# A second norm and half a mix moved to ScalarE, and attention's first rows loaded in halves

## The edit

In the recurrence layer, the second norm is applied by ScalarE (as scale and shift) and no longer by VectorE, at the head of ScalarE's turn. The mix `xk2` was a subtraction and a fused multiply-add on VectorE; ScalarE now scales the present token's half (`mix_now`), and one fused instruction on VectorE adds the past one's. GpSimd takes this norm's power before that of the layer's first norm.

In attention, the first sequence's rows are loaded in two halves of the tokens, 24 transfers of half the size, and its first eight units wait for the first half alone. Its two sets of maxima are sent from ScalarE's queue. Fills of the wide tiles change place on VectorE and GpSimd. The next layer's weights are loaded from ScalarE's queue, one by one, with the later ones, and no longer by SyncE between two sequences. Two small tiles make their areas larger by 256 and 128 bytes.

```diff
@@ sync (attention)
+        def spread_halves():
+            sp.wait_ge(rows_filled[0], FILLS)
+            for half in range(2):
+                for i, done in enumerate((part1_done, part2_done, part3_done)):
+                    for n, (parts, rows, terms) in enumerate(((q_parts[i], q_rows[0], TERMS_Q[i]),
+                                                              (k_parts[i], k_rows[0], TERMS_K[i]))):
+                        sp.wait_ge(done, n + 1)
+                        for r_ in terms:
+                            sp.dma_start(rows[r_:SPREAD * D:SPREAD, :, half_of(half)], parts[:, half_of(half)])\
+                              .then_inc((first_rows_loaded, rows_loaded)[half], 16)
...
-        spread(0)
+        spread_halves()
         spread(1)
-        send_max(0, 0)
         for b in range(SEQS):
-            send_max(b, 1)
+            if b >= 1:
+                send_max(b, 1)
             if b + 2 < SEQS:
                 spread(b + 2)
-            if b == 0:
-                sp.wait_ge(constants, constants_count)
-                load_next(sp)
@@ gpsimd (attention)
         fill_constants(pool)
+        norm_in.take_power(pool, 0)
         fill_q(pool, 0)
...
-        norm_in.take_power(pool, 0)
         fill_k(pool, 1)
...
-        third_part(1, 0)
-        third_part(1, 1)
         norm_in.take_power(pool, 2)
         fill_k(pool, 2)
         fill_q(pool, 2)
+        third_part(1, 0)
+        third_part(1, 1)
@@ scalar (attention); called behind move_max(0, 0), and in body(0) behind move_max(0, 1)
+        def send_first_max(half):
+            act.wait_ge(maxT_done, half + 1)
+            for i in range(3):
+                act.dma_start(q_rows[0][MAX_ROW + i:MAX_ROW + i + 1, :, half_of(half)],
+                              max_partsT[i * HEADS:(i + 1) * HEADS, half_of(half)]).then_inc(max_loaded, 16)
@@ tensor (attention)
-            if u == 0:
+            if b == 0 and u == 0:
+                pe.wait_ge(first_rows_loaded, ROWS)
+            if u == (HALF if b == 0 else 0):
                 pe.wait_ge(rows_loaded, ROWS * (b + 1))
...
-        move_max(0, 0)
         for u in range(HALF, UNITS):
             scores(0, u)
+            if u == HALF + 1:
+                move_max(0, 0)
@@ vector (attention)
-        fill_k(dve, 0)
         dve.wait_ge(x_first, X_LOAD)
         norm_in.take_moments(dve, 0, x_tile(0))
+        fill_k(dve, 0)
@@ recurrence layer
-    norm_1 = Norm(small, sem, "norm_1", minus_half, None)
+    norm_1 = NormOnAct(small, sem, "norm_1", minus_half, None, xhat2_done)
@@ gpsimd
+            if after >= 1:
+                norm_1.take_power(pool, b + 1)
             if after >= 3:
                 norm_x.take_power(pool, b + 3)
-            if after >= 1:
-                norm_1.take_power(pool, b + 1)
@@ scalar
+        def mix_now(b):
+            act.wait_ge(xn2T_done, 2 * b + 1)
+            if b >= 1:
+                act.wait_ge(mixed2, b)
+            act.activation(now2[:, :], xn2T[:, 1:1 + TOK], ACT.Copy, scale=w["ffn_mix_k"][:, :]).then_inc(xn2T_done, 1)
...
         def body(b):
             after = SEQS - 1 - b
+            norm_1.apply(act, b, lambda t: xhat2[:, t, :], lambda t: x1[:, t, :])
             if after >= 2:
                 first.apply_x(act, b + 2)
             if after == 1:
                 r.normalize(act, 0, first=True)
             move_x2T(b)
+            mix_now(b)
@@ vector
         def mix2(b):
-            dve.wait_ge(xn2T_done, b + 1)
-            dve.tensor_tensor(step2[:, :], xn2T[:, 1:1 + TOK], xn2T[:, 0:TOK], ALU.subtract)\
-               .then_inc(mixed2, 1)
-            dve.wait_ge(mixed2, 2 * b + 1)
-
-            dve.scalar_tensor_tensor(out=xk2[:, :], in0=step2[:, :], scalar=w["ffn_mix_k"][:, :],
-                                     in1=xn2T[:, 0:TOK], op0=ALU.mult, op1=ALU.add).then_inc(mixed2, 1)
+            dve.wait_ge(xn2T_done, 2 * b + 2)
+            dve.scalar_tensor_tensor(out=xk2[:, :], in0=xn2T[:, 0:TOK], scalar=past_share[:, :], in1=now2[:, :],
+                                     op0=ALU.mult, op1=ALU.add).then_inc(mixed2, 1)
...
-            norm_1.apply(dve, b, lambda t: xhat2[:, t, :], lambda t: x1[:, t, :], xhat2_done)
+        dve.tensor_scalar(past_share[:, :], w["ffn_mix_k"][:, :], -1.0, 1.0, ALU.mult, ALU.add).then_inc(decay_done, 1)
@@ weights
-        def load_next(queue):
-            load(queue, items_0f, weights_0f)
-
-        later = [(item, weights_1a) for item in items_1a] + [(item, weights_1f) for item in items_1f]
+        later = [(item, weights_0f) for item in items_0f] + [(item, weights_1a) for item in items_1a]
+        later += [(item, weights_1f) for item in items_1f]
```

More of the change, by code:

```diff
@@ L123, in attention_layer @@
                     weights_loaded, weights_count, constants, constants_count,
-                    fill_constants, load_first, load_next, later_loads, sw):
+                    fill_constants, load_first, later_loads, sw):
     HEADS, D = 16, 8
@@ L189, in attention_layer @@
     rows_loaded = sem("rows_loaded")
+    first_rows_loaded = sem("first_rows_loaded")
     v_done = sem("v_done")
@@ L395, in body @@
                     move_max(b, 1)
+                if b == 0 and u == 2:
+                    send_first_max(1)
                 if b + 2 < SEQS and u == 4:
@@ L439, in scalar @@
         move_max(0, 0)
+        send_first_max(0)
         apply_in(2)
@@ L1708, in rwkv_layer @@
     minus_first = small("minus_first", [C, 1])
+    past_share = small("past_share", [C, 1])
     diff = sb("diff", [C, TOK])
@@ L1722, in rwkv_layer @@
     xhat2 = late("xhat2", [P, TILES, C])
-    step2 = late("step2", [C, TOK])
+    now2 = late("now2", [C, TOK])
     xk2 = late("xk2", [C, TOK])
@@ L1814, in gpsimd @@
         before.last_add(pool)
+        norm_1.take_power(pool, 0)
         norm_x.take_power(pool, 2)
-        norm_1.take_power(pool, 0)
         for b in range(SEQS):
@@ L1909, in scalar @@
         first.scale_xs(act, 1)
-        act.wait_ge(decay_done, 3)
+        act.wait_ge(decay_done, 4)
         distance(0, 0)
@@ L1951, in project_gate @@
         def project_gate(b):
-            pe.wait_ge(xn2T_done, b + 1)
+            pe.wait_ge(xn2T_done, 2 * b + 1)
             for t in range(TILES):
@@ L1959, in ffn @@
         def ffn(b):
-            pe.wait_ge(mixed2, 2 * b + 2)
+            pe.wait_ge(mixed2, b + 1)
             if b == 0:
@@ L2133, in vector @@
         first.second_variance(dve, 1)
-        dve.wait_ge(decay_done, 2)
+        dve.wait_ge(decay_done, 3)
         scan_top(0)
@@ L2273, in sandwich_kernel @@
         free, end = -(-nc.sbuf_base // 32) * 32, nc.sbuf_usable_end // 32 * 32
-        middle, right = free + 62 * 1024, free + 103 * 1024
+        middle, right = free + 62 * 1024, free + 103 * 1024 + 256
         attention_area = Area(nc, free, end)
@@ L2289, in sandwich_kernel @@
         high2_done, low2_done = sem("high2_done"), sem("low2_done")
-        rwkv_small_area = Area(nc, kept_area.at, kept_area.at + 640)
-        kept_area.at += 640
+        rwkv_small_area = Area(nc, kept_area.at, kept_area.at + 768)
+        kept_area.at += 768
         relu_area = Area(nc, kept_area.at, end)
@@ L2312, in sandwich_kernel @@
                              w_qkv, w_proj, b_proj, weights_0a, 16 * len(items_0a), constants, 6, fill_constants,
-                             load_first, load_next, later_loads, sw)
+                             load_first, later_loads, sw)
         experts = swiglu_experts_layer(nc, sw_area, ctx, banks, x, added[1], minus_half, w0, sw, at, prepare_rwkv,
```

## The program it belongs to

```python
# attention: 16 heads of 8, blocks of 128 tokens
scores = einsum('bnqhd,bnkhd->bnhqk', q, k) / sqrt(8)
scores = where(tril, scores, -inf); scores -= max(scores)
e = exp(scores); p = e / (sum(e) + 1e-06)
out = einsum('bnhqk,bnkhd->bnqhd', p, v) @ W_proj + b_proj
...
# recurrence layer, for each sequence
x = x + (sr * wkv(time_decay, time_first, k, v)) @ Wo.T
xn2 = layer_norm(x, ln2_g, ln2_b)
xx2 = token_shift(xn2)
xk2 = xn2 * ffn_mix_k + xx2 * (1.0 - ffn_mix_k)
xr2 = xn2 * ffn_mix_r + xx2 * (1.0 - ffn_mix_r)
kf = square(relu(xk2 @ Wk_ffn.T))
x = x + sigmoid(xr2 @ Wr_ffn.T) * (kf @ Wv_ffn.T)
```

## Baseline

| | |
|---|---|
| median of three runs | 858.96 us |
| profiled execution | 857.16 us, span 855.4 us |
| busy: TensorE / VectorE / ScalarE / GpSimd | 81% / 79% / 55% / 54% |
| chain that ended last, by engine | PE 29%, DVE 29%, POOL 14%, issue 12%, ACT 6%, DMA 5%, SyncE's queue 4% |

### Profiler output for the unedited kernel

One profiled execution on the slowest core, in us unless ns is written; L12 is line 12 of the kernel. 1 busy time (PEld: TensorE's weight loads), 2 busy tenths in 40 slices (PEclk: granted clock), 3 DMA queues, 4 the chain that ended last, 5 costly groups with the idle time before them and its releaser, 6 DMA issues.

```text
span 855.4 us, 16093 instructions
## 1 busy us (share of the span) xinstructions
PE 696.1 (81%) x5728; PEld 518.6 (61%) x5728; DVE 676.6 (79%) x1802; ACT 471.4 (55%) x939; POOL 462.7 (54%) x487
## 2 busy tenths in 40 slices
PE   3676998898786778888857888887569999999994
PEld 1345776676565667776535555555357777877773
DVE  4466778786875697888788989988768998898974
ACT  4324455555455235434626666765356667877664
POOL 7334455555566356565654454553445566565554
PEclk9579899999999889999979999988789999999998
DMA  5416224742200112211100000000035335534450
GB/s 146 91 27 123 51 49 100 144 90 48 54 4 3 50 51 67 85 51 54 48 1 0 1 1 0 2 0 1 0 126 189 122 137 198 173 122 166 149 186 25
DMA packets 40640, 62.73 MB, mean 73 GB/s; under 512 B 7976, under 2 KB 32184, under 8 KB 37488
## 3 DMA queue, kind: packets, MB, share of 16 engines
q1 hardware_dynamic: 32816, 58.72, 23.9%
q10 hardware_dynamic: 7744, 2.99, 1.8%
HBM read 46.24 MB, written 2.47 MB: 57 GB/s over the span
## 4 chain that ended last, share of the span: by engine, by line
PE 29%; DVE 29%; POOL 14%; issue 12%; ACT 6%; DMA 5%; SPq 4%; POOLq 0%; ACTq 0%; DVEq 0%
PE bank L1465 5%; POOL re_weighed_low L1335 5%; DMA at_q_rows<-at_max_partsT 4%; PE bank L878 2%; DVE sw_gated L1176 2%; PE bank L879 2%; PE bank L880 2%; PE bank L480 2%; PE bank L511 2%; PE bank L485 2%; SPq L236 2%; PE bank L462 2%; DVE sw_hidden L1186 2%; PE bank L527 1%; DVE re_weighed_low L1331 1%
## 5 line engine op out<-in xcount | busy, mean ns | idle before, releaser
L279 POOL TENSOR_SCALAR_AFFINE_SELECT at_probs<-at_probs 128x512 f32<-128x512 f32 x128 | 81.0, 635 | 105.6 <-ACT at_probs L381 104.7
L619 DVE TENSOR_REDUCE at_neg_max<-bank 128x4 f32<-128x512 f32 x128 | 86.2, 686 | 60.8 <-PE bank L485 59.8
L1335 POOL TENSOR_TENSOR re_weighed_low<-re_weighed,re_weighed_high 128x512 fp32r<-128x512 f32 x64 | 86.2, 1347 | 84.0 <-ACT re_weighed_high L1398 73.9
L381 ACT ACTIVATE at_probs<-bank 128x512 f32<-128x512 f32 x128 | 75.8, 594 | 90.2 <-PE bank L511 90.0
L1524 DVE SCALAR_TENSOR_TENSOR re_weighed<-bank,b,re_coefs 128x512 f32<-128x512 f32 x120 | 87.7, 743 | 16.1 <-PE bank L880 13.7
L1398 ACT ACTIVATE re_weighed_high<-re_weighed 128x512 fp32r<-128x512 f32 x128 | 77.7, 627 | 19.2 <-DVE re_weighed L1524 9.9
L1393 ACT ACTIVATE re_weighed<-re_weighed 128x512 f32<-128x512 f32 x64 | 40.3, 629 | 46.4 <-DVE re_weighed L1524 46.4
L1027 POOL TENSOR_TENSOR sw_weighed<-sw_hidden,sw_coefs 128x512 f32<-128x512 f32 x32 | 41.1, 1284 | 45.0 <-DVE sw_hidden L1186 44.9
L480 PE MATMUL bank<-at_mask,ident_bf 128*128 128x512 bf16 x128 | 52.2, 407 | 11.5 <-DVE at_neg_max L619 7.8
L1331 DVE SCALAR_TENSOR_TENSOR re_weighed_low<-re_weighed,re_weighed_high 128x512 fp32r<-128x512 f32 x64 | 61.0, 953 | 0.0
L511 PE MATMUL bank<-at_q_rows,at_k_rows 128*128 128x128 bf16 x512 | 50.2, 223 | 11.6 <-DMA at_q_rows<-at_max_partsT 9.5
(11 more groups left out here) (302 smaller groups left out, 1970.3 us busy)
## 6 DMA issues: line engine op xcount, KB each, us to landing
re_coefs<-rer_coefs_kept SPq DMA_DIRECT2D x24, 1280.0 KB, 7.1
sw_coefs<-swr_coefs_kept SPq DMA_DIRECT2D x64, 128.0 KB, 2.9
at_q_rows<-at_q SPq DMA_DIRECT2D x48, 128.0 KB
at_k_rows<-at_k SPq DMA_DIRECT2D x48, 128.0 KB
out<-x_tokens SPq DMA_DIRECT2D x8, 256.0 KB, 2.5
w<-in_L_ffn_eW ACTq DMA_DIRECT2D x2, 960.0 KB
at_q_rows<-at_max_partsT SPq DMA_DIRECT2D x48, 8.0 KB, 2.4
x_tokens<-in_L_attn_x SPq DMA_DIRECT2D x1, 256.0 KB, 2.9
```

The costliest lines, as they stand in the source:

```text
L279: pool.affine_select(out=slot, in_=slot, compare_op=ALU.is_ge, fill=0.0, base=0, pattern=[[0, GROUP], [1, P]], channel_multiplier=-1)\
L381: act.activation(probs[:, n % PROBS, :], key_bank[u % 2][:, :], ACT.Exp, scale=SCALE)\
L619: dve.tensor_reduce(neg_max[:, t, g * GROUP:(g + 1) * GROUP], score_bank[u % 2][:, :].rearrange("p (j k) -> p j k", k=P), AX.X, ALU.max, n ...
L1335: low = engine.tensor_tensor(weighed_low[:, s, :], weighed[:, i % HIDDEN, :], weighed_high[:, s, :].bitcast(FP32), ALU.subtract)
```

## Timing with the edit

Slower: a run takes 1.3% more time than it did.

The changed kernel takes 868.83 us, the median of four runs (868.16 to 871.02), against 858.29 us before: the ratio is 1.013, 95% interval 1.0114 to 1.0147. It is 10.5 us slower. The profiled execution took 868.16 us, its span 866.4 us; VectorE is busy 76% of it (79% before) and ScalarE 57% (55%).

What follows compares the result with a forecast made beforehand. It took a chain of waits to bound attention's start and ScalarE the recurrence loop. About 12 us won and 14.5 us lost against 858.29 us gave 861.5 us, range 852 to 868; slower had chance 0.53.

Steps and rivals of the forecast that it cites:

- The main cause: Recurrence layer: the second norm's apply on ScalarE delays the move and all behind it, 14.5 us in seven turns.
- What VectorE saved per turn: Recurrence layer: VectorE's 1.7 us saved per turn would only become waiting, as ScalarE is on the loop.
- The prediction's 2.1 us per turn: Recurrence layer: waiting for power and shift, then the apply of about 1.65 us, make each turn about 2.1 us later.
- attention's gain: Attention as a whole: about 12 us won, from its start and TensorE's wait, less ScalarE's longer issues.
- The prediction's first sentence: Whole kernel: the change wins time in attention's start and loses about as much in the recurrence layer.
- ScalarE's longer issues: Attention: ScalarE's longer issues and the weights' traffic give back about 2 us.
- The start: Attention's start: with rows in halves, the main loop begins near 48.5 us instead of 54.9 us, 6 us won.
- The low clock at the loop's start: Start of attention's main loop: the prediction named no slow clock there, so its cost was put at nothing.
- The wait for the second sequence's maxima: Attention: TensorE's wait of up to 5.8 us goes, with some 2 us at the lower clock behind it.

## Afterwards

### Why the time came out above the prediction, though its direction was right

**The main cause, as forecast.** The kernel became slower because the second norm of the recurrence layer was moved from VectorE to the queue of ScalarE, at a place in that layer's loop where all later steps of the turn wait for it. The prediction sized this at 14.5 us. With attention's change alone the kernel took 853.63 us, so the recurrence part costs 15.2 us; with only the norm put back on VectorE (and GpSimd's powers in their old order) it took 855.55 us, against 868.83 us with it on ScalarE. That is 13.3 us for one norm of four tiles per sequence; the two runs' intervals overlap (0.991 to 0.9972 and 0.994 to 0.9979 of before).

**The loop.** In each turn VectorE's moments lead through the norm, TensorE's transposes, ScalarE's move of them, the gate's projection and the exponentials to GpSimd's sums and back to VectorE. In the profile before, in the turn that begins at 489.89 us, the last exponential ended at 498.79 us and GpSimd started on the sums 0.08 us after it. GpSimd also needs VectorE's scan `denom`, which ended shortly before, at 498.22 us (start us, us, instruction):

```profile
497.00 1.22 DVE L2032 TENSOR_TENSOR_SCAN rk_denom<-rk_exps 128x512 f32<-128x512 f32 x1
```

So VectorE, which ran without a pause from 489.8 us to there, was only 0.6 us ahead of ScalarE. Work taken from VectorE wins nothing while ScalarE is not earlier, and work added on ScalarE's way lengthens the turn. After the change the way from GpSimd's power (the root of the variance's reciprocal, with which the norm begins) to ScalarE's move was 4.43 us and no longer 2.58 us, and turns came 25.27 us apart, 23.2 us on average before in the same three turns. What VectorE saved per turn, 1.7 us by the prediction, became waiting: it idled 3.29 us ahead of the mix.

**Its two halves, where one was mis-sized.** The prediction's 2.1 us per turn were power and shift, the new apply, and in full the first norm's apply (1.64 us on ScalarE), which now stood between the second norm and the move, where it had been hidden beside the power. With that apply moved into an idle stretch of ScalarE the kernel took 864.75 us, 4.1 us less, and a turn 24.4 us. So the order is 0.9 us of it, and not 1.64 us. Without that apply the prediction's terms leave 0.5 us; 0.95 us were measured from power to move (3.53 us, against 2.58 before). That is the norm itself on ScalarE: the shift of 0.20 us on GpSimd behind the power, four tiles in 1.65 us where VectorE took 1.12 us, and 0.57 us of waiting for the transposes behind the last tile's norm, which the prediction had at nothing. The two errors nearly cancel, so that the right sum of 2.1 us is in part luck.

**The mix.** It was taken to be off the loop, and it is: with the mix wholly on VectorE the kernel took 868.22 us, the same within the spread of the runs.

**The step that failed: attention's gain was put at 12 us and was 4.8 us.** The prediction's first sentence, that the recurrence loses about as much as attention wins, fails with it: the loss was three times the gain. This, not the recurrence, put the time above the range. The 12 us were 6 us at attention's start and some 8 us for a wait of TensorE and the low clock behind it, less 2 us for ScalarE's longer issues. In attention TensorE transposes each sequence's row maxima in two halves; the starts of these transposes show where the lead came and went (it is 3.6 us at the recurrence layer's first scan in these two profiles, and 4.8 us between the medians of the runs):

| sequence, half | before, us | after, us | lead, us |
|---|---|---|---|
| 0, second | 57.80 | 51.82 | 6.0 |
| 1, first | 71.23 | 67.78 | 3.5 |
| 1, second | 90.11 | 80.98 | 9.1 |
| 4, second | 174.11 | 164.10 | 10.0 |
| 5, second | 202.18 | 197.45 | 4.7 |
| 6, second | 230.18 | 225.38 | 4.8 |

- *The start*, forecast at 6 us, gave 6.0 us. The second sequence's rows, which wait for the first's second half, set it: they came at 48.6 us. The small cast of the first maxima, which had taken 5.58 us, took 0.18 us once GpSimd's fills no longer ran beside it. The Trainium skill, page "SBUF — State Buffer", section "Who interferes with whom", says that VectorE and GpSimd share a pair of ports under an exclusive lock that a cast can need; the trace agrees, since the long cast ended at 46.58 us and GpSimd's fill at 46.54 us, as two rows of the timeline before show (start us, us, instruction):

```profile
41.00 5.58 DVE L628 CAST at_max_parts<-at_neg_max 128x32 bf16<-128x32 f32 x1
43.03 3.51 POOL L227 MEMSET at_q_rows<- 128x4096 f32 x1
```

- *The low clock at the loop's start* was put at nothing in the prediction and took 2.5 us of the lead. From the one pair of transposes to the next TensorE did the same matmuls in 12.82 us of busy time before and in 15.36 us after, at a granted clock of 1.00 and of 0.83 (window, us; busy us of TensorE, its weight loads, VectorE, ScalarE and GpSimd; clock; share and GB/s of transfers; first before, then after):

```profile
57.80:71.23 13.43, 12.82 (x215) 9.47 (x216) 8.84 (x25) 7.18 (x14) 7.64 (x11) 1.00 0.26 55
44.00:48.00 4.00, 0.61 (x3) 0.28 (x4) 3.14 (x4) 0.20 (x1) 2.54 (x1) 0.50 0.53 95
48.00:52.00 4.00, 4.00 (x24) 2.32 (x23) 2.63 (x4) 1.72 (x5) 0.00 (x0) 0.50 0.04 10
54.00:60.00 6.00, 4.59 (x67) 3.64 (x71) 4.67 (x10) 2.91 (x6) 2.07 (x4) 1.00 0.00 1
```

```profile
51.82:67.78 15.96, 15.36 (x215) 11.10 (x216) 8.86 (x25) 7.30 (x14) 7.67 (x11) 0.83 0.22 46
44.00:48.00 4.00, 0.61 (x4) 0.34 (x4) 0.00 (x0) 0.06 (x1) 0.00 (x0) 0.50 0.39 75
48.00:52.00 4.00, 2.50 (x16) 1.65 (x16) 2.14 (x6) 1.62 (x3) 1.28 (x2) 0.50 0.01 2
52.00:58.00 6.00, 6.00 (x55) 4.04 (x54) 1.66 (x3) 1.46 (x3) 1.27 (x2) 0.55 0.02 4
```

After the change TensorE had stood nearly idle while the rows and maxima came (0.61 us busy in 4 us), and the loop, from 47.3 us on, began at 1.2 GHz: 0.50 and then 0.55 granted up to 58 us. Before, TensorE was as idle from 44 to 48 us, but what it then did at 0.50, from 48 to 52 us, was the first sequence's second half of plain scores; the loop behind them, from 54.9 us on, ran at the full 2.4 GHz.

- *The wait for the second sequence's maxima*, forecast to go with 8 us in all, gave 5.7 us: the way from the first half's transposes to the second's was 18.9 us before and 13.2 us after. The wait fell from 5.8 to 1.75 us, and the low clock behind it went (granted 0.50 from 85.60 to 90.11 us before, 1.00 from 78.08 to 80.98 us after). Without the weights ahead of them the maxima were sent at once, but the last took 6.81 us to land beside the third sequence's rows; sent from ScalarE's queue it took 6.81 us too, and the kernel 868.57 us. The Trainium skill, page "DMA: Bandwidth & Descriptors", section "Issuing engines are not separate DMA queues", says that all queues' transfers run on the same engines and interleave; the trace agrees, with 6.81 us from either queue.
- *ScalarE's longer issues*, forecast at 2 us, cost 5.3 us at one place, between sequences 4 and 5. The next layer's seven loads, put ahead in ScalarE's list, pushed the last layer's two 960 KB loads further into a turn's row transfers: the second was issued 1.9 us and no longer 6.2 us behind the last of them. The issue of the small load behind the second of them held ScalarE's queue for 7.18 us, and with it the exponentials. With one empty place put into the list ahead of the last layer's loads, so that they are issued later, it held 5.01 us and the kernel took 864.78 us, 4.1 us less. The sum of such holds hardly grew: before the change two issues behind these loads took 2.88 and 4.01 us, and their turn, from sequence 3 to 4, was 28.4 us, with 28.1 and 28.0 us in the next two. After, the turn with the 7.18 us hold was 33.4 us, the next one 27.9 us. So it was the one long hold that cost time, and not the sum.
- Another 1.2 us of lead went in the second layer; no run followed it, and its cause stays open. With 0.9 us won between the second and the fifth sequence, the lead adds up: 6.0 - 2.5 + 5.7 + 0.9 - 5.3 - 1.2 = 3.6 us.

### What to carry to other kernels

An engine's busy share does not say which engine may take more work. Follow the loop: here the less loaded of two engines stood on it at the spot where the work was added, and what the more loaded one saved became waiting. When work joins an in-order queue, write down what now stands between it and the next instruction that others wait for. A list of background loads is a schedule too: put something in front, and check against which traffic each large load now runs, and what stands behind its issue. When an engine starts its main stretch earlier, look whether the stretch that used to run at the low clock ahead of it has gone.

### What the runs showed of the hardware that was not expected

- The issue of a 64 KB load behind two of 960 KB held its engine's queue for 7.18 us with the rows' transfers beside it, 4.01 us before the change and 5.01 us with one empty place in the list. ScalarE stood idle for 6.35 us of the 7.18 us ahead of its next instruction.
- Cutting 12 transfers of 128 KB between SBUF tiles into 24 of 64 KB cost nothing in all: from first issue to last landing it was 17.5 us (12.56 to 30.06), and 17.3 us before (13.74 to 31.03).
- The last of three transfers of 8 KB took 6.81 us to land beside such row transfers, from either of two queues; the median of these transfers over the whole kernel after is 2.5 us from SyncE's queue.
